# An adaptive-norm block: the first batch's bias taken from its tile on chip, rows loaded ahead, and the second batch's transposes and affine steps in halves

**Profile.** How to read it: one execution, slowest core, us unless ns; L and a number is a source line. 1 busy time by engine, 2 the same in 40 slices (tenths; PEclk the granted TensorE clock), 3 DMA queues, 4 the chain that set the end, 5 groups by cost and what they waited for, 6 DMA issues and landing times.

```text
span 1008.2 us, 12879 instructions
## 1 busy us (share of the span) xinstructions
PE 924.3 (92%) x4364; PEld 431.8 (43%) x4364; DVE 597.6 (59%) x1379; ACT 432.1 (43%) x652; POOL 137.1 (14%) x127
## 2 busy tenths in 40 slices
PE   4948668868999999999999999999999999999998
PEld 1324334333444444444444444444444444444443
DVE  5988989994899983338988863322223332222312
ACT  2475757468877742256255233312223331222200
POOL 3011202033333321122022001100000110000000
PEclk9969788989999999999999999999999999999999
DMA  8658365720000032240533314230000212000001
GB/s 283 189 125 230 99 193 167 236 78 32 22 21 26 15 136 84 92 136 13 167 72 98 81 47 194 74 104 0 0 0 1 73 42 95 0 0 0 11 32 42
DMA packets 33738, 83.44 MB, mean 83 GB/s; under 512 B 2848, under 2 KB 2976, under 8 KB 30624
## 3 DMA queue, kind: packets, MB, share of 16 engines
q1 hardware_dynamic: 32544, 74.54, 22.4%
q0 software_dynamic: 1152, 8.39, 4.5%
HBM read 64.04 MB, written 18.87 MB: 82 GB/s over the span
## 4 chain that ended last, share of the span: by engine, by line
PE 68%; DVE 16%; ACT 6%; issue 5%; DMA 5%; SPq 0%; POOL 0%; DVEq 0%; ACTq 0%
PE ps L1211 33%; PE ps L1247 22%; PE ps L1200 4%; DMA xa<-x_dram 4%; PE ps L1178 3%; DVE hid L846 3%; DVE st L765 2%; PE ps L1166 2%; PE ps L1223 2%; DVE R L832 1%; ACT xa L493 1%; ACT w_all L555 1%; ACT h L503 1%; PE ps L1258 1%; DMA w_all<-wmod_dram 1%
## 5 line engine op out<-in xcount | busy, mean ns | idle before, releaser
L1211 PE MATMUL ps<-h,w_all 128*128 128x512 f16 x1920 | 416.5, 379 | 3.3 <-ACT w_all L555 2.5
L1211 PEld LDWEIGHTS ps<-h,w_all 128*128 (+1 forms) x1920 | 187.7, 98 | 229.5 <-ACT w_all L555 3.0
L1247 PE MATMUL ps<-w_all,hid 128*128 128x512 f16 x1056 | 229.7, 379 | 0.4 <-DVE w_all L1093 0.4
L1247 PEld LDWEIGHTS ps<-w_all,hid 128*128 128x128 f16 x1056 | 103.3, 98 | 123.9 <-issue 0.9
L889 DVE SCALAR_TENSOR_TENSOR hd<-ps,col,sg 128x512 f32<-128x512 f32 x80 | 59.9, 749 | 128.7 <-ACT sg L525 128.3
L525 ACT ACTIVATE sg<-ps,col 128x512 f32<-128x512 f32 x80 | 54.8, 685 | 170.6 <-PE ps L1211 170.3
L914 DVE SCALAR_TENSOR_TENSOR hd<-ps,col,gbB 128x512 f32<-128x512 f32 x32 | 24.0, 751 | 140.5 <-PE ps L1247 140.1
L493 ACT ACTIVATE xa<-xa,ln_sb 128x512 f32<-128x512 f32 x60 | 44.0, 805 | 125.9 <-DVE ln_sb L775 125.9
L1200 PE MATMUL ps<-hid,w_all 128*128 128x512 f16 x352 | 89.1, 415 | 8.1 <-DVE hid L846 8.0
L540 ACT ACTIVATE hid<-hd 128x512 f16<-128x512 f32 (+1 forms) x88 | 55.0, 628 | 85.7 <-DVE hd L889 69.7
L1178 PE MATMUL ps<-WQ,work 128*128 128x512 f16 x384 | 85.4, 379 | 6.3 <-DVE work L794 3.2
(11 more groups left out here) (116 smaller groups left out, 766.1 us busy)
## 6 DMA issues: line engine op xcount, KB each, us to landing
R<-x_dram SPq DMA_DIRECT2D x16, 1024.0 KB, 6.9
xa<-x_dram SPq DMA_DIRECT2D x14, 1024.0 KB, 5.6
hid<-idx_dram SPq DMA_DIRECT2D x44, 256.0 KB, 5.5
R<-bias_dram POOLq DMA_DIRECT2D x8, 1024.0 KB, 9.0
out_dram<-R SPq DMA_DIRECT2D x32, 256.0 KB, 2.2
x_dram<-R SPq DMA_DIRECT2D x7, 1024.0 KB, 5.1
w_all<-wmod_dram SPq DMA_DIRECT2D x6, 1024.0 KB, 13.2
h<-idx_dram SPq DMA_DIRECT2D x11, 256.0 KB, 2.6
```

Source lines behind the costliest of these rows:

```text
L1211: ins = nc.tensor.matmul(bank(GU[2 * s + t]), W[wp][:, bass.ds(at, P)], h2[hp][:, s, k], start=(k == 0 and i == 0), stop=(k == K - 1 and i ...
L1247: ins = nc.tensor.matmul(bank(QY[par]), hid[hp][:, bass.ds(at, P)], W[wp][:, w_at:w_at + BLK], start=(j == 0 and i == 0), stop=(j == J - 1 ...
```

**Starting point.**

| what | value |
|---|---|
| time, median of 3 runs | 1009.84 us (1009.22 to 1011.77) |
| the profiled execution: its time, its span | 1010.04 us, 1008.2 us |
| busy: TensorE, VectorE, ScalarE, GpSimd | 92%, 59%, 43%, 14% of the span |
| TensorE busy, tenths, slices 1 to 10 (0 to 252 us) | 4 9 4 8 6 6 8 8 6 8 |
| VectorE busy, tenths, slices 11 to 15 (252 to 378 us) | 8 9 9 9 8 |
| granted TensorE clock, mean | 0.971 |
| x rows of batch 0's blocks 2 and 3: issued, landing after | 81.66 us, 10.74 us; 124.83 us, 11.95 us |
| the index loads that stand ahead of them: issuing over at | 77.77 us; 118.11 us |

**Reference program.**

```python
# x: (2, 2048, 512); mod = silu(c) @ wmod gives sa, ca, ga, sb, cb, gb per batch
h = layernorm(x) * (1 + ca) + sa
Q = relu(rope_rotate(h @ W_Q));  H = tanh(Q + hh_b)
o = group_norm(H, 32 groups) * weight + bias
x = x + ga * swapaxes(o, -2, -1).reshape(B, T, C)     # rows come out of channels
h = layernorm(x) * (1 + cb) + sb
gate, up = h @ lut[gate_idx].T, h @ lut[up_idx].T     # 1376 wide, 16-entry table
x = x + gb * ((silu(gate) * up) @ lut[down_idx].T)
```

**Change tried.** Batch 0's bias rows are no longer stored to DRAM: the transfer that adds them reads the on-chip tile. Batch 1's still go through DRAM. GpSimd now issues the addition for block q ahead of the low parts of that block's rows. The loads of x for block q+2 are issued in block q, behind the index loads. In block 0 of batch 0 the statistics of the next rows come before the second centering, and ScalarE's order is changed: normalisation first, then the second square and the summed chunk, then the bias rows. The first gate unit of group 0 waits for one built chunk less. In batch 1 the second half of the next rows' transposes stands behind one more gate unit, and so does the second half of the affine step on ScalarE.

```diff
-    bias_dram = nc.dram_tensor("bias_dram", (BATCH, P, K * C), F32, kind="Internal").ap()
+    bias_dram = nc.dram_tensor("bias_dram", (P, K * C), F32, kind="Internal").ap()
@@ SyncE, batch 0
-            def store_bias(b):
-                sp.wait_ge(bias_rows_ready, b + 1)
-                sp.dma_start(bias_dram[b], bias_rows[b]).then_inc(bias_out, 16)
+            def store_bias():
+                sp.wait_ge(bias_rows_ready, 2)
+                sp.dma_start(bias_dram, bias_rows[1]).then_inc(bias_out, 16)
             for q in range(NB):
-                if 0 < q < NB - 1:
-                    load_x(x_toks[0, q + 1], q + 1)
                 if q + 1 < NB:
                     reach(sp, x2_out, 16 * q)
                     load_rows((q + 1) % 2, rows_of_block(0, q + 1))
                 last = q == NB - 1
                 if last:
-                    store_bias(1)
+                    store_bias()
                     load_early_rows()
                 if q == 0:
                     load_idx(AHEAD, 0)
-                    store_bias(0)
                 for w in range(AHEAD * (q + 1) + (q == 0), AHEAD * (q + 2) - last):
                     load_idx(w, w % 2)
+                if q + 2 < NB:
+                    load_x(x_toks[0, q + 2], q + 2)
                 for s in ((), (SB,), (CB, GB), ())[q]:
                     load_mod(s)
@@ GpSimd
                 r = R_A[n] % 2
                 pool.wait_ge(rows_in[r], 16 * (R_A[n] // 2 + 1))
-                pool.wait_ge(bias_out, 16 * (b + 1))
-                nc.gpsimd.dma_start(R[r][:], bias_dram[b], accum_op=ALU.add).then_inc(rows_added[r], 16)
-            for q in range(NB - 1):
+                if b == 0:
+                    pool.wait_ge(bias_rows_ready, 1)
+                else:
+                    pool.wait_ge(bias_out, 16)
+                nc.gpsimd.dma_start(R[r][:], bias_rows[0] if b == 0 else bias_dram, accum_op=ALU.add) \
+                  .then_inc(rows_added[r], 16)
+            add_bias_rows(0, 0)
+            for q in range(1, NB):
                 add_bias_rows(q, 0)
-                split_lo(q + 1, hq[0], hq[1])
-            add_bias_rows(NB - 1, 0)
+                split_lo(q, hq[0], hq[1])
@@ ScalarE, batch 0, attn_block
-                square(q, 1)
-                if q == 0:
                     tanh(q, 3)
+                    norm(q + 1)
+                    square(q, 1)
+                    summed_out(w, 0)
                     act.wait_ge(row_ready, 1)
                     make_bias(0)
-                if not last:
-                    norm(q + 1)
-                if q:
+                else:
+                    square(q, 1)
+                    if not last:
+                        norm(q + 1)
                     tanh(q, 3)
-                summed_out(w, 0)
+                    summed_out(w, 0)
                 square(q, 2); square(q, 3)
@@ ScalarE, end of batch 0
-            act.wait_ge(bias_out, 16 * BATCH)
+            act.wait_ge(bias_out, 16)
+            for r in range(2):
+                act.wait_ge(rows_added[r], 16 * NB // 2)
@@ ScalarE, batch 1, attn_block
                         attn_unit_silu(q, 1)
-                        for h in range(2):
-                            if not last:
-                                affine(m + 1, CA, SA, 1, hq[0], lambda: act.wait_ge(q_ready, A * n + A), halves=(h,))
-                            if h == 0:
-                                square(n, 3)
+                        if not last:
+                            affine(m + 1, CA, SA, 1, hq[0], lambda: act.wait_ge(q_ready, A * n + A), halves=(0,))
+                        square(n, 3)
                         attn_unit_hi(q, 0); attn_unit_hi(q, 1)
-                        for i in range(2, 2 * S):
-                            attn_unit_silu(q, i); attn_unit_hi(q, i)
+                        attn_unit_silu(q, 2)
+                        if not last:
+                            affine(m + 1, CA, SA, 1, hq[0], lambda: None, halves=(1,))
+                        attn_unit_hi(q, 2)
+                        attn_unit_silu(q, 3); attn_unit_hi(q, 3)
@@ VectorE, batch 0, attn_block, q == 0
                     masks(w + 1, 1)
+                    rope_relu(q, q, 3)
+                    stats(q + 1)
                     center(q, 1)
-                    rope_relu(q, q, 3)
                 else:
                     masks(w + 1, 1)
                     rope_relu(q, q, 0); rope_relu(q, q, 1); center(q, 0); rope_relu(q, q, 2); center(q, 1)
-                if not last:
+                if q and not last:
                     stats(q + 1)
@@ TensorE, group 0
-            pe.wait_ge(w_built, SUMMED)
                     for s in range(S):
                         pe.wait_ge(lo_ready, K * (LN_B[s] + 1))
+                        pe.wait_ge(w_built, SUMMED - S + 1 + s)
                         gate_up(g, 0, s)
@@ TensorE, batch 1, attn_block
                         if not last:
-                            transpose_x(m + 1, n)
+                            transpose_x(m + 1, n, halves=(0,))
                         gate_up(g, 3 + 2 * q, 0)
+                        if not last:
+                            transpose_x(m + 1, n, halves=(1,))
                         gate_up(g, 3 + 2 * q, 1)
```

**Forecast.** The kernel was taken as bound by TensorE from 250 us on and by a ring of waits between engines before that. Terms -3.5 + 1.75 - 2.7 = -4.45 us gave 1005.4 us, range 1001.5 to 1010.0.

**Outcome.** The kernel needs nearly the same time, 0.27% less.

The changed kernel takes 1007.5 us (median of 7 runs) against 1009.84 us: ratio 0.9973, 95% interval 0.9961 to 0.9985, that is 2.7 us less (1.5 to 3.9) by the ratio. The profiled execution took 1007.95 us, its span is 1006.1 us.

A forecast was written before the change was run, and what follows sets the result against it.

The forecast's parts named there:

- The loads ahead: Batch 0's attention blocks: loads of x issued 3.9 and 6.7 us earlier cover both VectorE waits for next rows, -3.5 us.
- The bias rows on ScalarE's path in block 0: Batch 0: bias rows (2.55 us) and second square (0.6) join the path, statistics start 1.3 us earlier; about +1.75 us.
- A gate unit in the stall between the transposed halves: Batch 1: a 5.3 us gate unit fills TensorE's stalls of 0.59, 1.19 and 1.11 us; -2.9 us, counted as 2.7.
- The earlier first gate unit: Group 0: the 2.5 us wait ahead of it goes, but reappears at the last of VectorE's down tables; 0.
- The way to slower: Ahead of GpSimd's first split: two bias transfers delay the next projection about 13 us, time near 1016 us; slower overall 0.15.

**Why the prediction came out near in its sum and wrong in two of its terms.**

The kernel became 2.7 us faster (ratio 0.9973, interval 0.9961 to 0.9985), where 4.45 us were forecast. The gain is 0.27%, just under the 0.3% to which the prediction gave its best chance. The main cause of the gain is the earlier loads of x in batch 0: done alone, they make the kernel 3.5 us faster (0.9965, 0.9952 to 0.9978), and VectorE's waits for these rows are gone. The rest of the change adds up to nothing that helps: the new order in block 0 costs time, the earlier first gate unit gains about as much, and the split halves gain nothing. That the sum came near owes something to luck: the 2.7 us that the halves did not give were nearly made up by 2.3 us at the first gate unit that the prediction had at nothing.

- **The loads ahead, forecast -3.5 us: right.** VectorE's two waits for rows of x (3.5 us before) are gone, and blocks 1 and 2 reach their sums (the matmuls of masks against the table) 3.6 us sooner, with the loads alone as in the changed kernel. Measured whole, the two blocks became shorter by more, 4.7 and 4.9 us. The rest is time of the sums by the granted clock, and the kernel with the halves alone had as much with the old loads, so it is not put down to the loads.
- **The bias rows on ScalarE's path in block 0, forecast +1.75 us: right.** The rows behind that number, 2.55 us of bias rows and 0.6 of a square less 1.3 of a centering, add up to 1.85. The path from the first projection to the sums took 38.4 us in the three traces with the new order and 36.8 to 36.9 in the five with the old one, so the order costs 1.5 us. With the old order put back in the changed kernel the whole was 2.3 us faster, and block 0 took 47.8 us, not 50.0; 0.6 us of that is the clock of the sums. That the bias no longer goes through DRAM bought nothing on this path: with the old order it took 36.83 us without that trip and 36.87 to 36.91 with it.
- **A gate unit in the stall between the transposed halves, forecast -2.7 us: wrong.** The step that failed is "a gate unit now fills them, so they are gone". Done alone it changed nothing (0.9998, 0.9989 to 1.0008), and the three stalls of 0.6 to 1.2 us came back in front of that very gate unit as waits of 0.7 to 1.3 us for VectorE's hidden rows, with 0.4 us more ahead of each projection. A wait that ends last hides another that ends just before it. What set the pace of these blocks was VectorE: with about 2 us a block of its work left out (six of nine steps of an inverse square root), the stretch fell by 2.2 us in the old order and by 3.8 us in the new, and only then was the new order ahead there, by 0.5 us. Part of that lead is where VectorE's and GpSimd's subtractions happened to meet. Which of VectorE's operations ahead of the hidden rows would have to move for the rest of these waits was not tried.
- **The earlier first gate unit, forecast 0: wrong.** The step that failed is that VectorE, which builds the down tables there without a pause, would not start them sooner, so that the 2.5 us would reappear at the last table. VectorE was busy, but it did not hold TensorE: with the old wait put back in the changed kernel the wait for the last table was 0.2 us in both, though TensorE reached it 2.6 us later, counted from the last sum. VectorE takes the hidden rows of TensorE's units between the tables in order, so the tables moved with the units. The kernel with the old wait was 2.3 us slower (each ratio has an interval of 1.1 us or more either way). Of the 2.5 us, 1.6 returned as a wait at the second unit, so 1.1 us stay (175.4 and 175.6 us from the last sum to group 1 with the old wait, 174.5 without). In three of five traces with the old wait the granted clock behind it fell as well, to 0.86 over 12 us, and the stretch took 177.1 to 177.3 us.
- **The way to slower, GpSimd held about 12 us by each of two transfers: did not happen.** In the changed kernel its first low parts began 7.1 us behind the two issues, about 3.5 us after their input was made, as in the kernel before. ScalarE waited for them, TensorE did not. With block 0's order put back they began as soon as their input was there. What held them otherwise is open.

Measured one by one, the parts give -3.5, +2.3, -0.2 and -2.3 us, -3.7 in all against -2.7 measured; each carries an interval of about 1 us or more either way, so the two do not contradict each other. The stretches of the traces, at the same granted clock, give -3.6, +1.5, +0.9 (batch 1 with the halves) and -1.1 us, -2.3 in all.

**What to carry to other kernels.**

A stall is worth its length only if no other wait ends just behind it: before filling it, look up what the next instruction would wait for, and whether that engine has slack over the whole period (here VectorE had little). Work moved onto an engine must be placed where that engine was waiting anyway: 2.55 us that were free in ScalarE's wait, and a square, cost 1.5 us net a few instructions later. The early loads were the whole gain: they needed a free buffer and a place in the queue ahead of what had blocked them. For differences of 1 to 2 us, compare a stretch in several traces and at the same granted clock: here one stretch took 175.6 or 177.1 us with the same program.

**What the runs showed of the hardware.**

A gap ahead of dense matmuls cost more than itself in some executions. Five traces have an idle gap of 2.5 us before the first gate units. In three of them (the loads alone, the halves alone, and the changed kernel with the old wait) TensorE's granted clock in the 12 us behind the last sum was 0.86, that is, part of the stretch at 1.2 instead of 2.4 GHz, and the stretch to group 1 took 177.1 to 177.3 us. In two (the kernel before, and that kernel with VectorE's work cut) it was 1.00, and the stretch took 175.6 and 175.4 us. In the three traces without this gap it was 1.00 and 174.5 us. The kernel before and the one with the halves alone have the same program up to there, so the program does not settle it, and what does is not shown. The Trainium skill (TensorE: Matmul & The Clock Gate, Part 1) says that a hardware block sets this clock by how busy the engine has been recently. That the falls came only behind the gap agrees with it; why two traces with the same gap had none, these runs do not show.

GpSimd's subtractions slow VectorE's operations with two tensors. In the changed kernel two of VectorE's subtractions took 3.21 us while GpSimd's ran from 475.55 us; before the change, with GpSimd done by 477.9 us, the same two took 1.29 us:

```profile
476.92 3.21 DVE L915 TENSOR_TENSOR hid<-hd,hid 128x512 f16<-128x512 f32 x2
```

```profile
475.55 4.03 POOL L439 TENSOR_TENSOR work<-h,work 128x512 f16<-128x512 f32 x2 [4.60 <-ACT work L513]
```

```profile
481.60 1.29 DVE L907 TENSOR_TENSOR hid<-hd,hid 128x512 f16<-128x512 f32 x2
```

The Trainium skill (GPSIMD Engine Reference, Specifications) says that GpSimd's ways to the on-chip memory are shared with VectorE and that VectorE's instructions with two inputs there contend for them; these rows agree. Before the change GpSimd's subtraction ran beside two smaller steps of VectorE instead, which took 1.13 us each where their like took 0.29. So the new order moved the cost and raised it by about 0.2 us a block, which is part of the 0.4 us more ahead of each projection.
